# A placement kernel: work of a table lookup moved between five stages of a fused tower

## What was changed

- S4D: the last sums are copied out of PSUM (`evacuate(NCH - 1)`) ahead of the leaves, with 3 leaves behind it and 2 more behind the first copy into `h`. The statistics and the root of the first LayerNorm are issued in the S4D block. Biases, the first half of the attention weights and one more chunk of indices are loaded there; a new home for `sums` frees the place.
- The spreads of chunks 3 to 16 go from VectorE to GpSimd (`pool_spreads`).
- The schedule constants change: fewer parts at the end of S4D, in the scan's start and in its second half, more in attention and behind the scan (`GATE_PARTS` 2 to 4, over 12 instead of 11 gate blocks).
- Of sequence 0's 11 gate/up blocks 8 stay within the scan, 3 follow it.
- Routing: the one-hot choice is issued ahead of the maximum, the gather of tokens ahead of the sum of the weights; the last weights and the spreading of them go into the FFN block. GpSimd's addition into `h` waits for the logits.
- The scan's projections become one product of 96 rows instead of one of 64 and one of 96 (three copies of 32). Fewer matmuls keep TensorE busy without a use (`WARM`).

```diff
@@ -95,18 +98,23 @@
 POWERS_PARTS = (0, 0, 0, 3)
-SUMS_PARTS = (5, 9)
-FIRST_PARTS = 7
-A_PARTS = ((0, 2, 0, 1, 12), (3, 2, 0, 2, 7))
+SUMS_PARTS = (6, 0)
+FIRST_PARTS = 9
+A_PARTS = ((5, 2, 0, 1, 12), (3, 2, 0, 2, 7))
 ROUTER_PARTS = (4, 0)
 F_PARTS = [3, 9]
-SCAN_PARTS = (7, 2, 3, 2)
-N_PARTS = ([0, 0, 0, 0, 0, 0, 0, 0, 0, 0, 0, 1, 0, 0, 0, 0],
-           [0, 1, 1, 1, 2, 1, 1, 2, 1, 2, 1, 1, 1, 1, 0, 0])
-LAST_PARTS = 10
-GATE_PARTS = 2
-WARM = (3, 10, 3, 0, 6, 2, 3, 10, 6, 0)
+SCAN_PARTS = (5, 1, 4, 0)
+N_PARTS = ([0, 1, 0, 1, 1, 0, 0, 0, 0, 1, 0, 1, 0, 0, 0, 0],
+           [0, 0, 0, 1, 0, 1, 0, 1, 0, 1, 0, 1, 0, 1, 0, 0])
+LAST_PARTS = 4
+GATE_PARTS = 4
+SCANNED, SHARED = 8, 10
+GATE_ORDER = [(0, k) for k in range(SHARED)] + [(1, k) for k in range(IB - 1)] + [(0, IB - 1), (1, IB - 1)]
+WARM = (0, 10, 2, 0, 6, 10)
...
@@ -193,11 +202,27 @@
             c, part = divmod(self.parts, 9)
             if part < 7:
                 self.merge(eng, c, part)
-            elif part == 7 and c + 2 < len(LCH):
+            elif part == 7 and c + 2 < VECTOR_SPREADS:
                 self.spread(eng, c + 2)
             elif part == 8 and c + 2 < len(LCH):
                 self.keep(eng, c + 2)
             self.parts += 1
+    def pool_spreads(self, eng, place):
+        while self.pool_spreads_made < min((PARTS_BY[place] + 2) // 9 + WORDS, len(LCH)):
+            if self.pool_spreads_made == VECTOR_SPREADS:
+                eng.wait_ge(self.spread_r, VECTOR_SPREADS)
+            self.spread(eng, self.pool_spreads_made)
+            self.pool_spreads_made += 1
+    def more_leaves(self, eng, n):
+        for _ in range(n):
+            self.one_leaf(eng, self.leaves_made // 8, LEAF_ORDER[self.leaves_made % 8])
+            self.leaves_made += 1
     def scalar_leaves(self, eng, place):
...
@@ -237,7 +262,7 @@
             return lu.w[:, free[0]:free[0] + n]
         W = lent(NCH * 2 * HC * L0).rearrange("p (u r a q) -> p u r a q", u=NCH, r=2, a=HC)
         Q = lent(2 * 2 * HC * LC).rearrange("p (u r a q) -> p u r a q", u=2, r=2, a=HC)
-        mid = sb("mid", [P, 10, P])
+        mid = lu.leaf[:, :, :].rearrange("p j n -> p (j n)")[:, 0:10 * P].rearrange("p (j n) -> p j n", j=10)
         pool_own = lent(2 * HC * L0)
         pool_tmp = pool_own.rearrange("p (u r a q) -> p u r a q", u=2, r=2, a=HC)
@@ -253,7 +278,8 @@
         qv = flat_h[:, 0:2 * HC * LC // 2].rearrange("p (r a q) -> p r a q", r=2, a=HC)
         cg = [flat_h[:, j * 2 * P * NB:(j + 1) * 2 * P * NB].rearrange("p (r a c) -> p r a c", r=2, a=P) for j in range(3)]
         OUT = 4
-        sums = wa[0:L0, :, :, :].rearrange("p j k n -> p (j k n)").rearrange("p (c m a) -> p c m a", c=NB, m=HH * L1)
...
@@ -304,11 +330,17 @@
             lu.load(eng, 0)
             lu.load(eng, 1)
             lu.load(eng, 2)
+            eng.dma_start(C["bq"][:, :], d["bq"]).then_inc(C["bias_in"], 16)
+            for name in ("bk", "bv", "bo", "Wr", "br"):
+                tile = C[name]
+                eng.dma_start(tile[:, :], d[name].unsqueeze(0).broadcast_to([P, tile.shape[1]])).then_inc(C["bias_in"], 16)
+            for j in range(2):
+                eng.dma_start(wa[:, j], d["w_attn"][j]).then_inc(C["wa_in"][j], 16)
             for c in range(3, START_LOADS):
                 lu.load(eng, c)
             eng.wait_ge(by_token, NB)
-            for j in range(4):
+            for j in range(2, 4):
                 eng.dma_start(wa[:, j], d["w_attn"][j]).then_inc(C["wa_in"][j], 16)
         @block.gpsimd
@@ -357,6 +389,7 @@
             for i in POOL_CHUNKS:
                 powers(eng, step, settle, pool_tmp, i)
             assert n == G_STEPS + W_STEPS * len(POOL_CHUNKS)
+            inverse_root(eng, 0, C["mv1_r"], C["ve1"][:, :], C["rs1"][:, :], halves, None, C["rs1_r"])
...
@@ -408,12 +441,13 @@
                     first(i + 2)
                 evacuate(i - 1)
                 lu.scalar_leaves(eng, ("powers", i - 1))
-            lu.scalar_leaves(eng, ("powers", NCH - 1))
             evacuate(NCH - 1)
-            lu.scalar_leaves(eng, "sums")
+            lu.more_leaves(eng, 3)
             for c in range(NB):
                 eng.wait_ge(by_token, c + 1)
                 eng.activation(h[:, c], PS[:, c * T:(c + 1) * T, :], ACT.Copy).then_inc(h_done, 1)
+                if c == 0:
+                    lu.more_leaves(eng, 2)
         @block.vector
...
@@ -523,7 +557,8 @@
             lu.keep(eng, 1)
             lu.vector_parts(eng, ("powers", NCH - 1))
             lu.vector_parts(eng, "sums")
-            lu.vector_parts(eng, "start of attention")
+            eng.wait_ge(h_done, 1)
+            statistics(eng, [h[:, 0, t, :] for t in range(T)], C["st1"], C["mv1"], C["ve1"], C["st1_s"], 0, C["mv1_r"])
...
@@ -681,13 +704,10 @@
         @block.sync
         def _(eng):
-            eng.dma_start(bq[:, :], d["bq"]).then_inc(c_in, 16)
-            for tile, name in ((bk, "bk"), (bv, "bv"), (bo, "bo"), (wr, "Wr"), (br, "br")):
-                eng.dma_start(tile[:, :], d[name].unsqueeze(0).broadcast_to([P, tile.shape[1]])).then_inc(c_in, 16)
+            lu.load(eng, START_LOADS)
             for q in range(4):
-                fs = slice(q * FB // 4, (q + 1) * FB // 4)
-                eng.dma_start(w2[:, fs], d["W2"][:, fs]).then_inc(C["w2_in"][q], 16)
-            for c in range(START_LOADS, ATTN_LOADS):
+                eng.dma_start(w2[q], d["W2"][:, q * FB // 4:(q + 1) * FB // 4]).then_inc(C["w2_in"][q], 16)
+            for c in range(START_LOADS + 1, ATTN_LOADS):
                 lu.load(eng, c)
...
@@ -706,9 +726,8 @@
                 inverse_root(eng, i, mv2_r, ve2[:, :], rs2[:, :], halves, (y_r, i), rs2_r)
                 eng.wait_ge(y_r, i + 1)
+                eng.wait_ge(lg_r, i + 1)
                 eng.tensor_tensor(h[:, i], h[:, i], yn[:, :, :], ALU.add).then_inc(hb_r, 1)
-            root_h(0)
             eng.memset(pt[:, :, :], 0.0).then_inc(pt_zero, 1)
             eng.memset(mask[:, :], 0.0).then_inc(const_s, 1)
@@ -727,12 +746,16 @@
                 eng.wait_ge(const_s, 4 + T + 2 * (hd + 1))
             eng.affine_select(out=before[:, :, :], in_=before[:, :, :], compare_op=ALU.is_gt, fill=0.0,
                               base=0, pattern=[[P, T], [-1, SEQ]], channel_multiplier=1).then_inc(const_s, 1)
+            lu.pool_spreads(eng, "start of attention")
             for i in range(NB):
                 if i:
                     router(i - 1)
+                    lu.pool_spreads(eng, ("attention", i, 2))
                 if i + 1 < NB:
                     root_h(i + 1)
+                    lu.pool_spreads(eng, ("attention", i, 2))
             router(NB - 1)
+            lu.pool_spreads(eng, "routed")
         @block.scalar
...
             lu.scalar_leaves(eng, "routed")
-            spreading(NB - 1)
         @block.vector
...
@@ -860,16 +883,17 @@
                     eng.scalar_tensor_tensor(out=junk[:, 0:SEQ], in0=row, scalar=lg[:, t:t + 1], in1=before[:, t, :],
                                              op0=ALU.is_equal, op1=ALU.mult, accum_out=cnt[:, 1, t:t + 1]).then_inc(r_s, 1)
                     eng.wait_ge(r_s, base + 2 * t + 2)
-                eng.tensor_reduce(mx[:, :], row, AX.X, ALU.max).then_inc(r_s, 1)
                 eng.tensor_tensor(rank[:, :], cnt[:, 0, :], cnt[:, 1, :], ALU.add).then_inc(r_s, 1)
-                eng.wait_ge(r_s, base + 6)
-                eng.tensor_scalar(nmx[:, :], mx[:, :], -1.0, None, ALU.mult).then_inc(mx_r, 1)
+                eng.wait_ge(r_s, base + 5)
                 if i:
                     eng.wait_ge(p_g, i)
                 for t in range(T):
                     ins = eng.tensor_scalar(oh[:, t, :], slot[:, :], rank[:, t:t + 1], None, ALU.is_equal)
                 ins.then_inc(oh_r, 1)
+                eng.tensor_reduce(mx[:, :], row, AX.X, ALU.max).then_inc(r_s, 1)
+                eng.wait_ge(r_s, base + 6)
+                eng.tensor_scalar(nmx[:, :], mx[:, :], -1.0, None, ALU.mult).then_inc(mx_r, 1)
             def taken(i):
...
@@ -1001,14 +1023,15 @@
             def gather(i):
                 eng.wait_ge(oh_r, i + 1)
-                eng.wait_ge(es_r, i + 1)
-                for t in range(T):
-                    eng.matmul(PS[:, 2, SEQ:SEQ + 2], es[:, t:t + 1].broadcast_to([P, P]), ones[:, 0:2],
-                               start=(t == 0), stop=(t == T - 1))
                 for k in range(KB):
                     for t in range(T):
                         ins = eng.matmul(PS[:, 3, k * TOPK:(k + 1) * TOPK], yn[:, t, k * P:(k + 1) * P], oh[:, t, :],
                                          start=(t == 0), stop=(t == T - 1))
+                ins.then_inc(p_x, 1)
+                eng.wait_ge(es_r, i + 1)
+                for t in range(T):
+                    ins = eng.matmul(PS[:, 2, SEQ:SEQ + 2], es[:, t:t + 1].broadcast_to([P, P]), ones[:, 0:2],
+                                     start=(t == 0), stop=(t == T - 1))
                 ins.then_inc(p_g, 1)
...
```

(139 more changed lines are left out.)

87 lines of the change are left out of this document (44 added, 43 removed).

## The program it belongs to

```python
h = s4d(x)                                                    # (16, 256, 512) made from 64 complex states
h = h + linear_attention(layernorm(h))                        # elu(q)+1, elu(k)+1, 16 heads of 32
h = h + routed_ffn(layernorm(h))                              # top 32 of 256 tokens by a router logit, softmax weights, gelu
h = h + selective_scan(layernorm(h))                          # 16 states, recurrence over the 256 tokens
f = layernorm(h)
gate, up = f @ lut[gate_idx].T, f @ lut[up_idx].T             # indices 0..15, 1376 rows each
h = h + (silu(gate) * up) @ lut[down_idx].T
```

## The kernel as it stood

| | before |
|---|---|
| median of 3 executions | 545.24 us (544.27 to 545.56) |
| profiled execution, its own time | 545.81 us |
| its span on the slowest core | 544.0 us (536.0 to 544.0 over the cores) |
| DVE (VectorE) busy | 440.2 us, 81% |
| PE (TensorE) busy | 391.5 us, 72% |
| ACT (ScalarE) busy | 295.2 us, 54% |
| POOL (GpSimd) busy | 156.5 us, 29% |

### Profiler output for the unedited kernel

One profiled execution on the slowest core, in us unless ns is written; L12 is line 12 of the kernel. 1 busy time (PEld: TensorE's weight loads), 2 busy tenths in 40 slices (PEclk: granted clock), 3 DMA queues, 4 the chain that ended last, 5 costly groups with the idle time before them and its releaser, 6 DMA issues.

```text
span 544.0 us, 5634 instructions; the slowest of 8 cores (536.0 to 544.0 us)
## 1 busy us (share of the span) xinstructions
PE 391.5 (72%) x1934; PEld 270.4 (50%) x1934; DVE 440.2 (81%) x604; ACT 295.2 (54%) x392; POOL 156.5 (29%) x137
## 2 busy tenths in 40 slices
PE   0045695694499696896985647454796897999997
PEld 0045695351474452432534445343585784788443
DVE  4999995554597998565979897898999998799942
ACT  1159679294087173265686434744455650877810
POOL 5699700301004005000038643363333330000000
PEclk9997796788789899697986668557598898999999
DMA  5000001998010108221110000000000100110002
GB/s 160 1 1 1 1 2 39 282 173 317 1 40 0 39 2 282 98 55 36 29 39 2 0 0 2 0 0 0 11 29 2 39 2 0 40 39 20 1 0 77
DMA packets 9532, 25.31 MB, mean 47 GB/s; under 512 B 3744, under 2 KB 4384, under 8 KB 7968
## 3 DMA queue, kind: packets, MB, share of 16 engines
q1 hardware_dynamic: 9504, 24.96, 16.0%
HBM read 23.90 MB, written 1.05 MB: 46 GB/s over the span
## 4 chain that ended last, share of the span: by engine, by line
PE 24%; DVE 17%; issue 8%; ACT 4%; POOL 1%; DVEq 0%; ACTq 0%; POOLq 0%
PE PS L1724 12%; DVE sc_states L1516 8%; PE PS L1736 7%; DVE lu_leaf L188 2%; DVE sc_states L1524 2%; PE PS L1704 1%; DVE lu_w L188 1%; PE PS L563 1%; ACT lu_leaf L175 1%; ACT PS L1394 1%; PE PS L1672 1%; PE PS L1631 1%; ACT sc_bs L1382 1%; DVE sc_stz L579 0%; POOL sc_states L1327 0%
## 5 line engine op out<-in xcount | busy, mean ns | idle before, releaser
L175 ACT ACTIVATE lu_leaf<-lu_word,lu_lut,lu_step 128x1024 f32<-128x1024 uint8 (+2 forms) x119 | 138.3, 1197 | 44.6 <-DVE lu_w L188 25.5
L1327 POOL TENSOR_TENSOR sc_states<-sc_du,sc_bs 128x1024 f32<-128x1024 f32 x32 | 80.0, 2522 | 100.2 <-ACT sc_bs L1382 66.0
L188 DVE COPY_PREDICATED lu_leaf<-lu_word,lu_leaf 128x1024 f32<-128x1024 uint8 (+2 forms) x68 | 87.9, 1338 | 2.2 <-PEq L598 2.2
L1724 PE MATMUL PS<-sc_xn,lu_w 128*128 128x256 f32 (+1 forms) x352 | 83.8, 399 | 1.1 <-ACT sc_xn L1400 1.1
L188 DVE COPY_PREDICATED lu_w<-lu_word,lu_leaf 128x1024 f32<-128x1024 uint8 (+2 forms) x51 | 66.3, 1302 | 13.8 <-ACT lu_w L175 12.8
L1724 PEld LDWEIGHTS PS<-sc_xn,lu_w 128*128 128x128 f32 (+1 forms) x352 | 69.3, 200 | 12.5 <-ACT sc_xn L1400 1.4
L1516 DVE TENSOR_TENSOR_SCAN sc_states<-PS,sc_states 128x512 f32<-128x512 f32 x64 | 74.5, 1205 | 1.1 <-ACT PS L1394 1.0
L1394 ACT ACTIVATE PS<-sc_dt,sc_A 128x256 f32<-128x256 f32 x128 | 54.9, 466 | 37.7 <-DVE sc_states L1516 37.2
L543 PE MATMUL PS<-s_QB,lu_w 128*32 128x64 f32 x512 | 35.0, 241 | 45.9 <-ACT s_QB L378 35.1
L1704 PE MATMUL PS<-ident,sc_states 128*128 128x128 f32 x256 | 45.7, 338 | 16.5 <-DVE sc_states L1524 16.5
L543 PEld LDWEIGHTS PS<-s_QB,lu_w 128*32 128x32 f32 x512 | 34.5, 126 | 46.2 <-POOL lu_w L279 46.2
(11 more groups left out here) (213 smaller groups left out, 564.6 us busy)
## 6 DMA issues: line engine op xcount, KB each, us to landing
lu_word<-in_idx SPq DMA_DIRECT2D x15, 512.0 KB, 3.6
wa<-in_w_attn SPq DMA_DIRECT2D x4, 1024.0 KB, 11.5
w<-in_W SPq DMA_DIRECT2D x4, 1024.0 KB, 26.4
wa<-in_W SPq DMA_DIRECT2D x4, 1024.0 KB, 12.1
out_h<-h SPq DMA_DIRECT2D x4, 256.0 KB, 2.0
ff_b<-in_b SPq DMA_DIRECT2D x2, 256.0 KB, 4.0
lu_word<-in_idx SPq DMA_DIRECT2D x1, 384.0 KB, 3.1
s_xc<-in_xc SPq DMA_DIRECT2D x1, 256.0 KB, 4.2
```

The costliest lines, as they stand in the source:

```text
L175: eng.activation(out, self.bit(c, 0), ACT.Identity, bias=self.lut[:, 2 * j:2 * j + 1], scale=self.step16[:, j:j + 1]).then_inc(self.leaf_r, 1)
L188: eng.copy_predicated(part(to), self.bit(c, bit + 1), part(src)).then_inc(self.merged, 1)
L1327: eng.tensor_tensor(bu[:, n % RING], du[:, p], bs[:, n % RING, :].unsqueeze(1).broadcast_to([P, KB, SEQ]), ALU.mult).then_inc(bu_s, 1)
L1724: ins = eng.matmul(PS[0:m, gate_bank(b, k), j * SEQ:(j + 1) * SEQ], lu.w[:, at_w:at_w + m], fT[:, kb, :], start=(kb == 0), stop=(kb == KB ...
```

## Forecast, written ahead of the run

VectorE bounds most of the scan, TensorE the part behind it, waits the start of attention. The terms -10 +1 -3 -4 +3 -13 +6 sum to -20 us, from 545.2 to 525 us, range 514 to 537.

## Timing with the edit

Faster: a run takes 5.6% less time than it did.

The kernel after takes 514.24 us (median of 9 executions, 513.88 to 520.48) against 545.64 us for the kernel before in the same comparison (10 executions); the ratio is 0.944, 95% interval 0.941 to 0.948. The time is 31.4 us lower than before, against 20 us forecast.

The account below looks back on a forecast made before the run.

Parts of the forecast that it names:

- Start of attention 10 us earlier: Up to attention's first normalisation: last copy of the sums first, no parts behind it, early statistics; some 10 us earlier.
- Attention 1 us longer, routing and FFN 3 us shorter: Attention to FFN: seven more parts fit attention's idle VectorE at 1 us; routing and FFN lose waits worth 3 us.
- Scan start 4 us shorter: Start of the scan: merges lie on the chain, 1.24 us each; fewer parts and one projection take off 4 us.
- First half 3 us longer: Scan's first half: three more parts, costing 3 us.
- Second half 13 us shorter, as VectorE bounds it: Scan's second half: VectorE busy 80.14 of 84 us; ten parts and three gated blocks leave, some 15 us, counted as 13.
- the rival, that TensorE at a low clock holds this half: Scan's second half gives only 3 us, the tail drags by 20: 549 us; slower by over 0.3% had chance 0.05.
- Behind the scan 6 us longer: Behind the scan: three more gate/up blocks, 10.7 us, the first filling a wait; VectorE sets the pace; net 6 us more.
- Spreads off VectorE: Whole kernel: 14 spreads of 0.68 us leave VectorE, the little work the change saves.

## Looking back

### Why the prediction was right, and where it fell short

The kernel went from 545.6 to 514.2 us. The prediction had the direction right, and its range (514 to 537 us) holds the 514.2 us by 0.2 us, which is luck; the forecast gain, 20 us, was too small by 11.4 us. The main cause of the outcome is that work left the places where it was on the path: the scan's second half lost 16.6 us because lookup parts left VectorE, which is its bound (with ten of them put back it took 14.2 us more), the start of attention came 10.0 us earlier, and attention with the routing shrank by 9.8 us, mostly by waits that ended. The steps of the prediction:

- **Start of attention 10 us earlier.** It came 10.0 us earlier (102.2 to 92.2). With three leaves put back ahead of the last copy of the sums it came 3.6 us later, so the copy is a third of it. The rest, by the lookup parts that left and the statistics made early, was not taken apart.
- **Attention 1 us longer, routing and FFN 3 us shorter.** This is the step that failed. The stretch to the routed FFN shrank by 9.8 us. Cut at the same instructions, the seven extra lookup parts cost nothing that repeats (the stretch from attention's first product with its weights to the addition of the key bias, 15.6 us before, took 16.8 us in the changed kernel's trace and 15.7 to 15.8 us in those of four other runs with the same parts there), the stretch from key bias to value bias lost 4.9 us, that from the last residual to the logits 3.2 us, and that from the choice of tokens to the FFN 3.2 us. The first of these three was two waits of VectorE that the prediction did not look for: for an index chunk that was queued behind 4 MB of FFN weights (5.47 us on the slowest core, 3.3 us in the median) and for exponentials that ScalarE made behind a run of leaves (2.45 us there, 2.9 us in the median). The prediction took the stage as having idle time into which more work fits and did not ask what made it idle. That late transfers can hold this stage is shown: with the biases, all attention weights and the index chunk issued late, the start and attention took 6.8 us more together and the kernel's ratio to the kernel before rose from 0.944 to 0.957, with VectorE waiting 6.85 us for a bias. But 3.8 us of this lie at the start, where the kernel before did not have them, and the wait for the index did not come back, not even with the spreads on VectorE again; so what ended each of the two old waits was not isolated. The other two stretches were read from the traces, and a part of the last one is moved and not saved, as the last weights and their spreading now stand in the next stage.
- **Scan start 4 us shorter.** This step failed too. FFN and scan start together lost 0.6 us: merges left the chain, but leaves on ScalarE took their place ahead of the first decay, and the last routing weights were moved into this stretch. How much each took was not measured. The chain of the changed kernel, with the leaves in it:

```profile
255.44 0.60 issue
256.04 1.23 ACT lu_leaf L184
257.27 0.66 ACT lu_w L184
257.92 0.39 issue
258.31 2.36 ACT lu_leaf L184 x2
260.69 1.28 ACT L1439
```

- **First half 3 us longer.** Measured 0.8 us. The plan has four more parts there, of which one is a spread that GpSimd now makes; why the other three cost less than the forecast was not looked into.
- **Second half 13 us shorter, as VectorE bounds it.** Measured 16.6 us. With ten parts put back the stage went from 66.5 to 80.7 us, and the three gate/up blocks on top added only 1.9 us though they are 8.5 us of TensorE work. The mechanism held, and the rival, that TensorE at a low clock holds this half, fell. VectorE's busy time fell by 16.5 us rather than the 15 us counted in the prediction, of which it took only 13 us off.
- **Behind the scan 6 us longer.** Measured 4.9 us, for the reason given in part: the first block fills the place of idle matmuls. But the pace there is TensorE's (busy 52.8 of 55.5 us, one wait of 1.4 us among the blocks), not VectorE's as forecast, so the pace in this step was wrong and its size near by luck: twelve blocks at the 5.2 us of VectorE that the prediction gave each would be 62 us, while three blocks less the idle matmuls, 10.7 - 6.46 = 4.2 us, is TensorE's own pace. The parts aren't free there either: with three instead of four per block the stretch was 2.3 us shorter.
- **Spreads off VectorE.** The prediction counted them as the little work that is saved. With all 17 on VectorE again the ratio was 0.940 (0.935 to 0.946) against 0.944 (0.941 to 0.948): no gain that can be measured. With them on VectorE the scan and what follows it were 3.3 us slower, the stages ahead of it 4.5 us faster, most of that within their scatter.

On the logits, the trace before shows the second logit product on VectorE at 2.71 us while GpSimd adds into `h`, and the trace after at 0.69 us when GpSimd waits for it. The Trainium skill, page "SBUF — State Buffer", section "Who interferes with whom", says that VectorE and GpSimd share a pair of ports as an exclusive lock, and that a VectorE instruction with two inputs in SBUF contends with a GpSimd instruction that reads SBUF. The trace agrees for this pair, though the first logit product, with the same operands, took 0.70 us beside the same addition. It agrees for a second pair in the trace of the changed kernel: a root on GpSimd took 4.14 us beside three merges on VectorE, the last of which ended at 158.15 us, and 0.72 us with no merge beside it:

```profile
154.37 2.59 DVE L197 COPY_PREDICATED lu_leaf<-lu_word,lu_leaf 128x1024 f32<-128x1024 uint8 x2
...
154.55 4.14 POOL L608 TENSOR_TENSOR at_rs<-at_ve,halves 128x2 f32<-128x2 f32 x1 [26.27 <-DVE at_ve L619]
...
191.92 0.72 POOL L608 TENSOR_TENSOR at_rs<-at_ve,halves 128x2 f32<-128x2 f32 x1 [15.85 <-DVE at_ve L619]
```

### What to carry to other kernels

When work is packed into idle time, first ask of each idle stretch what ended it: a wait for a transfer, or for an engine that has other work ahead, is not only room for more work but time that may be won. Work that can go anywhere belongs away from the stage where its engine is the bound, even into a stage that looks busy: ten lookup parts cost 14.2 us inside the scan's second half and 2.3 us behind it. And where a second engine's blocks are moved along with them, count each engine by itself: here, with the ten parts back, having the three blocks back too saved 2.5 us over these two stages.

### What the runs showed of the hardware

- The spread of 128 x 1024 int32 words takes 0.69 us on VectorE and 2.78 us on GpSimd (median; 2.1 to 6.2 us over all shapes on the slowest core). The 6.2 us one ran beside 5.6 us of merges on VectorE; beside another, which took 2.77 us, a merge of 1.3 us took 2.12 us.
- Issuing is work of its own: with all attention weights and the biases issued at the end of S4D, SyncE's ten DMAs took from 91.8 to 98.8 us, 0.4 to 0.8 us each, and attention started behind the barrier at 99.3 us, though none of their data is needed for its first step.
- The same 512 KB index chunk landed 27.0 us after its issue behind the biases and 4 MB of weights, and 6.1 us after it when issued just ahead of the weights.
